# Last batch of a cross-attention kernel: product with the context in two halves, normalisation on two engines, all queues reordered

## The diff under test

For batch 31 alone, Z becomes two steps Zh 0 and Zh 1, each for four of the eight heads: the same 64 weight loads and matmuls with 128 columns. Zh 0 waits for the first two U of the batch, Zh 1 for the last two; each takes four banks (those of Zh 1 count under S). Each is followed by four copies zh of half the width. Y of the last pair becomes Yh 0 and Yh 1, two of the four head pairs each, accumulating in one bank; Yh 1 waits for the copies of Zh 1. Np of batch 31 may run on DVE as well as on GpSimd. `HEADAT`, `WIN`, `LATE`, `STAY` and nearly all values of `SHIFT` differ, so the order of every engine's list is a new one. The diff, with most of `SHIFT` left out:

```diff
--- before.py
+++ after.py
@@ -19,89 +19,90 @@
 
 ENTER = dict(rows=95, cols=92, rows32=95, cols32=95, grid=95)
 LEAVE = dict(rows=100, cols=162, rows32=100, cols32=140, grid=150)
-MODE = dict(q="rows", S="rows", Y="cols", Z="grid", o="cols32", s="rows32")
+MODE = dict(q="rows", S="rows", Y="cols", Yh="cols", Z="grid", Zh="grid", o="cols32", s="rows32")
 LAG = dict(PE=100, DVE=45, ACT=45, POOL=70, SP=50)
 COLD = (45000, 1.5)
 TABLE, LOAD = dict(gelu="gelu", E="exp", sexp="exp"), 1290
-WIN = (-46.7, 19.8)
-HEADAT = -935
+WIN = (-48.4, 20.6)
+HEADAT = -484
 PREP = 16
-LATE = (-2.5, -13, -5, -14.75, -7, 1.75, 11, 9.5)
-STAY = dict(full=2, rows=0.6, grid=0, cols=4, rows32=0.3, cols32=0)
+LATE = (-2, -12.75, 11, -4.25, 0.25, -1.75, 5.5, 8.75)
+STAY = dict(full=0, rows=0.6, grid=2, cols=1.5, rows32=1.5, cols32=0)
 PREFER = (0, 2)
 QUOTA = dict(S=6, Z=4, other=6)
 KEEP = 32
 SPARE = 0
 MARGIN = 1
 SHIFT = {
...
-    -3.5, "N0": -10, "Np": 36.75, "Np.0": 6.25, "Np.1": 4, "Np.2": 5, "Np.3": -13.75, "Np.4": 6, "Np.5": 3,
...
+    -7.25, "N0": 4, "Np": -6.75, "Np.0": 12.25, "Np.1": 12.5, "Np.2": 16.25, "Np.3": 11.75, "Np.4": 37.5,
+    "Np.5": 37.5, "Np.6": 12.25, "Np.7": 1.5, "Np0": -4.5, "O": -3.25, "O.0": -1.25, "O.1": 2, "O.2": -2.25,
...
 }
 
 SM = dict(qb=(0, 2), kb=(2, 2), vb=(4, 2), b1=(6, 8), pw=(14, 2), gamma=(16, 1), beta=(17, 1),
@@ -111,6 +112,7 @@
 
 
 COST = {
+    "Zh": (1880, 2080), "Yh": (960, 1190), ("zh", "ACT"): (220, 330), ("zh", "DVE"): (260, 350),
     "h0": (1200, 4250), "wk0": (450, 3800), "wq0": (450, 4500), "wv0": (450, 4700), "sm0": (450, 5300),
     "m0": (1250, 5300), "lx": (450, 4500), "lc": (1500, 4500), "wo0": (600, 5500), "w10": (700, 10000),
     "w20": (700, 13000), "l10": (700, 14500), "lh": (1700, 5500), "out": (500, 2200),
@@ -402,20 +404,35 @@
             if h % 2:
                 add("N", u - 1, on=A, at=u + LATE[3], after=[("E", u - 1), ("E", u)])
                 for i in (u - 1, u):
-                    add("Np", i, on=G, at=i + LATE[4], after=[("N", u - 1)])
+                    add("Np", i, on=G + A if n == NB - 1 else G, at=i + LATE[4], after=[("N", u - 1)])
                 add("U", u - 1, on=A, at=u + LATE[5], after=[("Np", u - 1), ("Np", u)])
         at = 8 * n + 7 + LATE[6]
-        add("Z", n, on=V, at=at, after=[("lt", n), *(("U", 8 * n + h) for h in range(0, 8, 2))],
-            banks=[("Z", n, r) for r in range(4)], kind="Z")
-        for r in range(4):
-            add("ze", n, r, on=P + A, at=at, after=[("Z", n), ("Y", n // 2 - 1) if n >= 2 else None],
-                empties=(("Z", n, r), "Z"))
+        if n < NB - 1:
+            add("Z", n, on=V, at=at, after=[("lt", n), *(("U", 8 * n + h) for h in range(0, 8, 2))],
+                banks=[("Z", n, r) for r in range(4)], kind="Z")
+            for r in range(4):
+                add("ze", n, r, on=P + A, at=at, after=[("Z", n), ("Y", n // 2 - 1) if n >= 2 else None],
+                    empties=(("Z", n, r), "Z"))
+        else:
+            for j in range(2):
+                add("Zh", n, j, on=V, at=at, after=[("lt", n), ("U", 8 * n + 4 * j), ("U", 8 * n + 4 * j + 2),
+                                                    ("Zh", n, 0) if j else None],
+                    banks=[("Zh", n, j, r) for r in range(4)], kind="S" if j else "Z")
+                for r in range(4):
+                    add("zh", n, j, r, on=P + A, at=at, after=[("Zh", n, j), ("Y", n // 2 - 1)],
+                        empties=(("Zh", n, j, r), "S" if j else "Z"))
         at = 8 * n + 7 + LATE[7]
         if n % 2:
             p = n // 2
-            add("Y", p, on=V, at=at, after=[("WSe",), *(("ze", n - i, r) for i in range(2) for r in range(4))],
-                banks=[("Y", p)], kind="other")
-            add("fin", p, on=A, at=at, after=[("Y", p), ("out", p - 2) if p >= 2 else None, ("uue",)],
+            if n < NB - 1:
+                add("Y", p, on=V, at=at, after=[("WSe",), *(("ze", n - i, r) for i in range(2) for r in range(4))],
+                    banks=[("Y", p)], kind="other")
+            else:
+                for j in range(2):
+                    add("Yh", p, j, on=V, at=at, after=[("WSe",), ("Yh", p, 0) if j else None] + [
+                        x for r in range(4) for x in (("ze", n - 1, r), ("zh", n, j, r))],
+                        banks=[] if j else [("Y", p)], kind="other")
+            add("fin", p, on=A, at=at, after=[("Y", p) if n < NB - 1 else ("Yh", p, 1), ("out", p - 2) if p >= 2 else None, ("uue",)],
                 empties=(("Y", p), "other"))
             add("out", p, on=D, at=8 * n + 8, after=[("fin", p)])
     return pl.order()
@@ -872,6 +889,30 @@
                             for a in range(2):
                                 t = mm(pb[r][64 * a:64 * a + 64, 0:256], CT[n % 2][z, b, :],
                                        heads(n)[z, :, a, :, 32 * b:32 * b + 32], b == 0, b == 7)
+                    t.then_inc(pe_steps, 1)
+                elif name == "Zh":
+                    n, j = key
+                    pb = take_all(*(("Zh", n, j, r) for r in range(4)))
+                    w.wait_ge(*last([("U", 8 * n + 4 * j + 2 * i) for i in range(2)]))
+                    w.wait_ge(d_ct[n % 2], 128 * (n // 2 + 1))
+                    for b in range(8):
+                        for r in range(4):
+                            z = slice(32 * r, 32 * r + 32)
+                            for a in range(2):
+                                t = mm(pb[r][64 * a:64 * a + 64, 0:128], CT[n % 2][z, b, :],
+                                       heads(n)[z, 2 * j:2 * j + 2, a, :, 32 * b:32 * b + 32], b == 0, b == 7)
+                    t.then_inc(pe_steps, 1)
+                elif name == "Yh":
+                    p, j = key
+                    if j == 0:
+                        take("Y", p)
+                    for x in lasts([x for r in range(4) for x in (("ze", 2 * p, r), ("zh", 2 * p + 1, j, r))]):
+                        w.wait_ge(*x)
+                    w.wait_ge(*done("WSe"))
+                    for i in (2 * j, 2 * j + 1):
+                        for a in range(2):
+                            t = mm(bank[place["Y", p]][64 * a:64 * a + 64, 0:256], WS[:, i * 64:(i + 1) * 64],
+                                   ZS[a][:, i, :, :, :], i == 0, i == 3)
                     t.then_inc(pe_steps, 1)
                 elif name == "Y":
                     p, = key
@@ -1125,10 +1166,16 @@
                     k = u % 16
                     w.wait_ge(*last([("E", u), ("E", u + 1)]))
                     e.reciprocal(rs1[:, k:k + 2, :], sum1[:, k:k + 2, :]).then_inc(dve_steps, 1)
+                elif name == "Np":
+                    u, = key
+                    w.wait_ge(*done("N", u & ~1))
+                    e.tensor_tensor(E1b[:, u % 16, :, :], E1b[:, u % 16, :, :],
+                                    rs1[:, u % 16, :].unsqueeze(2).to_broadcast([128, 2, 256]), ALU.mult).then_inc(dve_steps, 1)
                 elif name == "U":
                     u, = key
                     k = u % 16
-                    w.wait_ge(*last([("Np", u), ("Np", u + 1)]))
+                    for x in lasts([("Np", u), ("Np", u + 1)]):
+                        w.wait_ge(*x)
                     e.transpose(E1b[:, k:k + 2, :, :], E1b[:, k:k + 2, :, :]).then_inc(dve_steps, 1)
                 elif name == "ze":
                     n, r = key
@@ -1137,9 +1184,16 @@
                         w.wait_ge(*done("Y", n // 2 - 1))
                     e.tensor_copy(ZS[n % 2][:, :, :, r, :], bank[place["Z", n, r]][:, 0:256].rearrange(
                         "p (i m t) -> p i m t", i=4, m=2)).then_inc(dve_steps, 1)
+                elif name == "zh":
+                    n, j, r = key
+                    w.wait_ge(*done("Zh", n, j))
+                    w.wait_ge(*done("Y", n // 2 - 1))
+                    e.tensor_copy(ZS[n % 2][:, 2 * j:2 * j + 2, :, r, :],
+                           bank[place["Zh", n, j, r]][:, 0:128].rearrange(
+                               "p (i m t) -> p i m t", i=2, m=2)).then_inc(dve_steps, 1)
                 elif name == "fin":
                     p, = key
-                    w.wait_ge(*done("Y", p))
+                    w.wait_ge(*(done("Y", p) if p < NB // 2 - 1 else done("Yh", p, 1)))
                     w.wait_ge(*done("uue"))
                     if p >= 2:
                         w.wait_ge(d_out[p % 2], 16 * (p // 2))
@@ -1315,6 +1369,13 @@
                         w.wait_ge(*done("Y", n // 2 - 1))
                     e.copy(ZS[n % 2][:, :, :, r, :], bank[place["Z", n, r]][:, 0:256].rearrange(
                         "p (i m t) -> p i m t", i=4, m=2)).then_inc(act_steps, 1)
+                elif name == "zh":
+                    n, j, r = key
+                    w.wait_ge(*done("Zh", n, j))
+                    w.wait_ge(*done("Y", n // 2 - 1))
+                    e.copy(ZS[n % 2][:, 2 * j:2 * j + 2, :, r, :],
```

(2 more changed lines are left out.)

## What the kernel has to compute

```
# L0: x attends to [ctx, x], 16 heads of 16, mask over ctx
q = latents @ q_w + q_b ; k, v = (concat([ctx, x]) @ kv_w + kv_b)
a = softmax(where(mask, q k^T / 16, -inf)) ; y = (a v) @ out_w + out_b + x
out = gelu(rmsnorm(y) @ mlp_w1 + b1) @ mlp_w2 + b2 + x

# L1: 8 heads of 64 channels, 256 positions, queries from L0's result
xn = (in - mean) * rsqrt(var + eps) * gamma + beta      # mean over a whole batch
q = Wq xn + bq ; k, v = Wkv context + bkv
att = softmax(q k^T / 8) ; y = att v
out = in + Wo y + bo                                    # heads summed by Wo
```

## Where the time went without the edit

| | |
|---|---|
| runs, median of 3 | 607.35 us (606.39 to 607.54) |
| profiled execution | 606.93 us |
| its span, first to last instruction | 605.1 us |
| mean granted clock of TensorE | 0.986 |
| busy: TensorE, DVE, ScalarE, GpSimd | 570.3, 549.4, 504.6, 420.9 us |

### Its profile

One profiled execution on the slowest core, in us unless ns is written; L12 is line 12 of the kernel. 1 busy time (PEld: TensorE's weight loads), 2 busy tenths in 40 slices (PEclk: granted clock), 3 DMA queues, 4 the chain that ended last, 5 costly groups with the idle time before them and its releaser, 6 DMA issues.

```text
span 605.1 us, 20862 instructions
## 1 busy us (share of the span) xinstructions
PE 570.3 (94%) x8436; PEld 461.6 (76%) x8436; DVE 549.4 (91%) x1055; ACT 504.6 (83%) x1901; POOL 420.9 (70%) x420
## 2 busy tenths in 40 slices
PE   5799989999999999999999999999999999999894
PEld 4689878787788788887887777887877777776663
DVE  5897799989999989989999999998998999899983
ACT  2759789989899888988898888997899898968870
POOL 1543467777788767796578767896777966786681
PEclk9879999999999999999999999999999999999998
DMA  8214010011111101110111111101110111111110
GB/s 305 54 38 123 19 36 21 19 46 35 30 57 34 45 20 45 54 47 20 32 34 53 38 46 29 34 24 25 38 46 20 37 46 37 28 29 23 42 28 10
DMA packets 50079, 26.43 MB, mean 44 GB/s; under 512 B 38048, under 2 KB 48320, under 8 KB 49984
## 3 DMA queue, kind: packets, MB, share of 16 engines
q1 hardware_dynamic: 49984, 25.11, 15.1%
HBM read 22.99 MB, written 2.10 MB: 41 GB/s over the span
## 4 chain that ended last, share of the span: by engine, by line
PE 64%; DVE 22%; ACT 7%; DMA 2%; POOL 2%; issue 1%; SPq 0%
PE bank L654 59%; DVE E1b L1132 6%; DVE nm L1121 6%; PE bank L775 4%; ACT E1b L1308 2%; DMA E1b<-in_w 2%; DVE E L986 1%; ACT E L1205 1%; POOL E1b L1384 1%; ACT hm L1279 1%; DVE nm L976 1%; ACT L1279 1%; DVE gs L1070 1%; DVE QS L1114 1%; DVE PT L994 1%
## 5 line engine op out<-in xcount | busy, mean ns | idle before, releaser
L1384 POOL TENSOR_TENSOR E1b<-E1b,rs 128x512 f32<-128x512 f32 x256 | 264.0, 1055 | 87.5 <-DVE rs L1127 85.7
L1308 ACT ACTIVATE E1b<-bank,nm 128x256 f32<-128x256 f32 x512 | 238.0, 496 | 32.3 <-DVE nm L1121 31.5
L1121 DVE TENSOR_REDUCE nm<-bank 128x2 f32<-128x512 f32 x256 | 163.9, 673 | 9.3 <-PE bank L654 8.9
L1132 DVE STREAM_TRANSPOSE E1b<-E1b 128x1024 f32<-128x1024 f32 x128 | 156.4, 1227 | 10.3 <-POOL E1b L1384 9.4
L654 PE MATMUL bank<-ctx,QS 64*128 64x256 f32 x1024 | 134.2, 394 | 1.7 <-ACT PT L1213 1.1
L654 PE MATMUL bank<-E1b,CT 32*64 32x256 f32 x4096 | 121.8, 384 | 11.5 <-issue 4.9
L654 PEld LDWEIGHTS bank<-E1b,CT 32*64 32x64 f32 x4096 | 95.9, 134 | 32.4 <-issue 7.1
L1308 ACT ACTIVATION_READ_ACCUMULATOR E1b<-bank,nm 128x1 f32 x512 | 116.2, 227 | 0.0
L654 PEld LDWEIGHTS bank<-ctx,QS 64*128 64x128 f32 x1024 | 91.6, 186 | 25.3 <-issue 6.6
L1205 ACT ACTIVATE E<-bank,nm 128x128 f32<-128x128 f32 x256 | 91.2, 409 | 7.3 <-DVE nm L976 7.2
L1205 ACT ACTIVATION_READ_ACCUMULATOR E<-bank,nm 128x1 f32 x256 | 63.5, 248 | 0.0
(11 more groups left out here) (116 smaller groups left out, 821.9 us busy)
## 6 DMA issues: line engine op xcount, KB each, us to landing
CT<-in_hT SPq DMA_DIRECT2D x256, 32.0 KB, 1.9
hraw<-in_hT SPq DMA_DIRECT2D x8, 512.0 KB, 3.5
ctx<-in_ctx SPq DMA_DIRECT2D x32, 128.0 KB, 2.7
xnat<-in_xn SPq DMA_DIRECT2D x8, 256.0 KB, 2.7
E1b<-in_w SPq DMA_DIRECT2D x2, 1024.0 KB, 9.5
out<-y SPq DMA_DIRECT2D x16, 128.0 KB, 1.7
E1b<-in_kvw SPq DMA_DIRECT2D x2, 256.0 KB, 4.3
mski<-in_msk SPq DMA_DIRECT2D x32, 1.0 KB
```

The costliest lines, as they stand in the source:

```text
L1121: e.tensor_reduce(nm1[:, u % 16, :], bank[place["S", u]][:, :].rearrange("p (i t) -> p i t", i=2), AX.X, ALU.max, negate=True).then_inc(dv ...
L1132: e.transpose(E1b[:, k:k + 2, :, :], E1b[:, k:k + 2, :, :]).then_inc(dve_steps, 1)
L1308: t = e.activation(E1b[:, r, i, :], bank[bk][:, i * 256:(i + 1) * 256], ACT.Exp, bias=nm1[:, r, i:i + 1], scale=1.0, accum_out=sum1[:, r, ...
L1384: e.tensor_tensor(E1b[:, u % 16, :, :], E1b[:, u % 16, :, :], rs1[:, u % 16, :].unsqueeze(2).to_broadcast([128, 2, 256]), ALU.mult).then_i ...
```

## A guess before measuring

It took GpSimd's and DVE's queues as nearly equal bounds at the end. From 606.93: −4.2 (half Z, copies, Y), +2.0 (sharing), −1.0 (order) gave 603.7 us; forecast case 602.4 to 605, whole range 599.8 to 607.2.

## On the chip

Change in run time: -0.63%.

The changed kernel takes 603.27 us (median of 6 runs, 602.98 to 604.16), the kernel before 607.44 us beside it (6 runs, 605.5 to 608.34): ratio 0.9937 [0.9916, 0.9957], 4.2 us faster. The forecast was 603.7. The profiled execution took 603.94 us, its span 602.0.

What follows compares the result with a forecast made beforehand.

Steps and rivals of the forecast that it cites:

- Z in halves: Last Z: only the second half stays on the path, 1.97 us at full clock for 5.17, gaining 3.2 us.
- a half costs a whole: Rival for the last Z: about 25 ns per matmul whatever its columns, second half 3.5 us, total 605.2; chance 0.06.
- Copies and Y: After the last Z: half-width copies gain 0.2 us, Y's half 0.8, or 0 if not before Z's second half.
- The normalisation shared: Batch 31's multiplications partly on DVE: last transpose net 2.0 us later, bounds −0.8 to +7.3.
- it will hand DVE several: one to five of eight. I take three: Planner's sharing of batch 31's multiplications: three on DVE at 1.15 us each, +3.4 us of DVE time.
- sharing is nearly free: Rival for batch 31's normalisation: one or two multiplications in DVE's idle time, −0.5, total 601.2 us; chance 0.18.
- the slower rival: At the end: five blocked DVE multiplications delay the last transpose 6.0 to 7.3 us, total 608.7 to 610.0; chance 0.11.
- The order found anew: All queues reordered: 1.0 us gained from DVE's 1.63 us of idle time between 560 and 580 us.
- What would show it: List of trace signs for right or wrong: lengths of Z's halves, Y, the tail, DVE multiplications, TensorE's idle time.
- 8 matmuls of Y behind it: Sign of right at the kernel's end: only half of Y's 16 matmuls follow Z's second half.
- DVE multiplications near 1.1 us: Sign of right in batch 31: normalisation multiplications (E1b) on DVE take about 1.1 us each.
- TensorE's idle time from 0 to 560 us differing by more than 3 us: Sign of wrong, before the last batches: the new order changes TensorE's idle time by more than 3 us.

Runs made afterwards that it cites:

- e5: e1 with both halves of the last Z behind all four transposes of batch 31; 605.58 us, ratio 0.998.
- e4: Changed kernel with every second normalisation multiplication of batch 31 forced onto DVE, four of eight; 607.43 us, ratio 1.0023.
- e11: e1 with the first half of Y placed ahead of the second half of Z on TensorE; 601.9 us, ratio 0.992.
- e3: Changed kernel with all eight multiplications of batch 31 on GpSimd; the first half of Y also moved ahead of Z's second half; 603.36 us, ratio 0.9947.
- e2: Changed kernel (new order, one multiplication on DVE) with Z and Y of the last batch whole again; 607.08 us, ratio 1.0013.
- e12: e1 with 9 superfluous matmuls (18 records) over eight tiles in Z of batch 20; second half's start to Y's end 5.42 us, one run.
- e1: Order of the kernel before with the halves of Z and Y put in, all eight multiplications on GpSimd; 601.48 us, ratio 0.9929.
- e6: e1 with Z and Y of the last batch in three parts: heads 0 to 3, 4 and 5, 6 and 7; 606.14 us, ratio 0.9977.
- e7: e1 with 11 superfluous matmuls where TensorE waits before L0's first transposes; 603.91 us, ratio 0.9952.
- e9: e1 with 6 superfluous matmuls (12 records) into one tile in Z of batch 20; second half's start to Y's end 5.12 us, one run.
- e10: e1 with 24 superfluous matmuls (48 records) into one tile in Z of batch 20; 622.08 us, one run.

## Afterwards

### Why the prediction was right

The sum was right within its own range (602.4 to 605), and so was the mechanism of its main term. Two of its terms were mis-sized, by 2.45 us and 1.0 us in opposite directions; that the sum came out within 0.5 us of the measured time is in part luck.

- **Z in halves: right.** I said 1.97 us for the second half at full clock; it took 2.09, with 3.08 gained for 3.2. e5 shows the reason given, that the first half fills TensorE's idle time and the clock stays up; that it stays up is not certain, as e4's second half at 0.50 shows. The rival "a half costs a whole" is ruled out: 128 records in 2.09 us, of which one lasts 0.27, begin (2.09 − 0.27)/127 = 14 ns apart. The Trainium skill, "TensorE: Matmul & The Clock Gate", section "Wait — 56ns, not 53.3ns?", gives about 25 ns from start to start as the least; for matmuls into eight tiles of 32 x 64 this trace disagrees, and the measurement decides.
- **Copies and Y: right in sum, another way in part.** From Z's end to Y's end it took 602.37 − 599.45 = 2.92 us and now 599.22 − 597.34 = 1.88, 1.04 less for the forecast 1.0. But the first half of Y does not run ahead of the second Z, and for that case the prediction gave Y's 0.8 as 0. It runs beside the copies of the second half, and nothing of Y waits for them: the copies left the path in place of Y's first half. Putting it ahead gained nothing in e11 and a further 0.27 us in e3, where it fits into the wait.
- **The normalisation shared: mis-sized, +2.0 forecast, −0.45 measured** (e3 against the changed kernel). The step that failed is "it will hand DVE several: one to five of eight. I take three". The planner gave it one, and left DVE its two copies of batch 30 (0.72 us), which I had handed to ScalarE. The one took 0.91 us, and −0.45 lies inside the bounds (−0.8 to +7.3). It is the rival "sharing is nearly free", one or two on DVE and −0.5, that came true here. In the kernel's time it is worth less still, 0.45 − 0.27 = 0.18 us, because without it the planner put the first half of Y ahead (e3). That the two engines do not work side by side was right (e4's rows), and so was the slower rival's mechanism: four on DVE (e4) undo the gain.
- **The order found anew: −1.0 forecast, about nothing measured.** e2, with the order and one shared multiplication, is at 1.0013. DVE's idle time from 560 to 580 us did go, 1.63 us down to 0.09, but nothing came of it: from Z of batch 28 to Z of batch 30 pass 587.31 − 564.87 = 22.44 us, before 585.88 − 563.74 = 22.14, and e3, with that order and no sharing, has 8.25 us from Z of batch 30 to the last transpose's end, before it was 8.30. Z of batch 29, in the kernel before and in the changed one:

```profile
573.92 5.11 PE L654 MATMUL bank<-E1b,CT 32*64 32x256 f32 x128 [2.81 <-ACT E1b L1308]
577.11 5.40 PE L671 MATMUL bank<-E1b,CT 32*64 32x256 f32 x128 [3.58 <-ACT E1b L1362]
```

The new order leaves TensorE idle for 3.58 us there (in place of 2.81), and Z took 5.40 us in all four of its traces, in the changed kernel at a granted clock of 0.62 from 577.0 to 580.4. With the old order's 2.8 us of idleness it took 3.71 us, at full clock, in e5 and e12, and 5.05 to 6.67 in the eight other traces: a second place, behind the first 40 us, where executions of the same lists part. Of the +1.43 us at the start of the table, 1.13 were there at Z of batch 28 already. They go with the clock from 20 to 40 us in that execution, 0.57 against 0.74: e5, with the old order and 0.57 too, began that Z at 564.65.

- **Against each other:** the profiled execution gave −4.06 − 0.50 + 1.43 = −3.1, where the working had −4.2 + 2.0 − 1.0 = −3.2. The two wrong terms leave 1.45 us between them, and the +1.43 that makes up for it is scatter for the most part: this agreement is luck. By the medians the change is worth −4.2 (2.6 to 5.1 by the interval), 1.0 more than the working and about what the halves alone give (e1 −4.8); the forecast time is as near as it is because it starts from 606.93, where the six runs beside the changed kernel have 607.44.
- "What would show it": the clock near 1.0, the half of some 2 us and 6.7 us (6.86) to the end came; "8 matmuls of Y behind it" did not, all 16 stand there; DVE multiplications near 1.1 us were one of 0.91; "TensorE's idle time from 0 to 560 us differing by more than 3 us" did not come (22.3 before, 22.8 after).

### What to carry to other kernels

Where the last product of a kernel waits for its last inputs, split it so that the part whose inputs are ready runs in the wait: the gain is that part, and the full clock for the rest, and it must come from there, since the same split behind the wait gave about 1 us of 4.8. Splitting further is not free: each part issues as many instructions as the whole, and with a third part the stream of instructions set the pace. Price a term by what the planner does with it, and read the lists again after each edit: e3's edit moved Y too. Where single executions of the same lists differ by 3 us far ahead of the change, compare lengths between two events near the change, not the span.

### What the runs showed that I had not expected

**Instructions can bound TensorE.** Its instructions come in packets of 16 KB on a DMA queue of their own, 68 in e6 (1.11 MB). e6 shows the sequence: work resumes at 593.60, the next packet starts at 594.7, and after 127 records TensorE stands until 597.08, 3.5 us after it resumed; in e12 it resumes 3.5 us after the second half's start. The packets before the pauses of e7, e9 and e12 start at 598.5, 599.2 and 597.0, so TensorE resumes 2.3 us after the packet in e6, e7 and e12, and 2.7 in e9. A whole Z, 128 records in 3.71 us, shows the pause in none of the tails here; halves (2.09) and the parts of 64 columns do when a block ends inside them or early in Y. That the packet is what TensorE waits for is inferred from these times and from the pause moving as e12 forecast. Why it starts 1.1 us after the block is entered (e6), and takes some 2.3 us to be of use, no run shows. The Trainium skill, "Runtime: NRT & Kernel Launch", section "Instruction fetch mechanics", has the blocks of 256 instructions, fetched while the one before is executed, and calls the crossing mostly hidden. The size agrees; here the crossing was hidden at the pace of whole Zs and, with halves, only where the block's end fell behind a wait or behind the last matmul (e10, e1).

**A tile is the unit that is busy.** Twelve more records into one tile cost 2.5 us in e9, 0.21 each, and the 18 over eight tiles in e12 0.82 (4.53 − 3.71). Nine matmuls over eight tiles put two, so four records, into one of them, and 4 x 0.21 = 0.84: the fullest tile sets the price. This is the 0.22 us of the prediction's working, seen by itself.
